# Six blocks in one kernel: tables of the opening on GpSimd, a recurrence on state differences, softmax sums on pairs of tiles

### What does this kernel compute?

```python
# block 1: attention over a 7x7 window, 4 heads of 32, with a relative bias
attn = softmax(q . k_window + bias);  x = x + wo @ (attn @ v_window) + bo
...
# block 5: attention over all 1024 positions, l2-normed q and k
sim = jnp.einsum('bihd,bjhd->bhij', q, k) * SCALE
attn = jax.nn.softmax(sim, axis=-1)
out = jnp.einsum('bhij,bjhd->bhid', attn, v)
...
# block 6: a recurrence over the 1024 positions
def step(yt, wx_t):
    yt = jax.nn.sigmoid(wx_t + yt @ Vt)
    return (yt, yt)
_, ys = jax.lax.scan(step, y0, jnp.swapaxes(Wx, 0, 1))
```

### What was edited?

- Block 1: GpSimd makes all four heads of `bt0`. VectorE makes `bias0` pattern by pattern, each ahead of the step that reads it first (the last one in step 2). The bias columns of q and k are made while the group statistics wait for TensorE and ScalarE. A dummy square root stands ahead of the first real one.
- Block 5: eight `p3` tiles in place of four. VectorE adds the tiles of two neighbouring steps into `s3`, and the matmuls with ones run once for such a pair; the last two steps have their own. The result is copied in two halves, and the division comes two steps later than before.
- Block 6: one full iteration stays. The five after it leave the PSUM tile as it is and add the product of the weights with the difference of the last two states (`dl`, fp32r, made by VectorE). The sum of the output is made in halves as the last states come, and the store is issued ahead of the test; the branch stores again if it is taken.
- Blocks 2 to 4: only some semaphores are replaced by others.

```diff
+P3 = 8
...
-        p3 = [l4(f"p3_{i}", [P, N]) for i in range(4)]
+        p3 = [l4(f"p3_{i}", [P, N]) for i in range(P3)]
+        s3 = l4("s3", [P, 2, 2, N])
...
+        dl = [l5(f"dl{i}", [P, N + 1], F32R) for i in range(2)]
+        sum5 = l5("sum5", [P, N])
+        cnt = l5("cnt", [P, 4])
...
-            sp.wait_ge(S("st"), STAGES)
-            sp.dma_start(img(out), st[:, :]).then_inc(S("store"), 16)
-            sp.wait_ge(S("store"), 16)
+            for a, c in enumerate(HALVES):
+                sp.wait_ge(S("rn_out"), a + 1)
+                sp.dma_start(img(out)[:, c], sum5[:, c]).then_inc(S("store"), 16)
+            sp.wait_ge(S("store"), 32)
...
-                for h in range(2, HEADS):
+                for h in range(HEADS):
...
+            def l3_sums(j):
+                if j % (NB // 2) == 0 and j:
+                    pe.wait_ge(S("l3_oe"), 2 * (j // (NB // 2)))
+                for h in range(HEADS):
+                    if h % 2 == 0:
+                        pe.wait_ge(S("l3_add"), 2 * j + h // 2 + 1)
+                    i = mm(pp[2][D3 * h:D3 * h + D3, HALF:N], one3[:, :], s3[:, j % 2, h // 2, h % 2 * HALF:h % 2 * HALF + HALF],
+                           start=(j % (NB // 2) == 0), stop=(j % (NB // 2) == NB // 2 - 1))
+                i.then_inc(S("l3_sum"), 1)
             for u in range(len(Q3) // 2):
                 b, a, k, _ = Q3[2 * u]
                 for p in (2 * u + 2, 2 * u + 3):
@@ -985,14 +1001,19 @@
                     l3_item(STEP3[u])
                 pe.wait_ge(S("l3_exp"), 2 * u + 2)
                 if k == 0 and u:
-                    pe.wait_ge(S("l3_oe"), u // NB)
-                for o, one in ((0, False), (HALF, True)):
-                    for h in range(HEADS):
-                        w = one3[:, :] if one else v3[:, b, k, D3 * h:D3 * h + D3]
-                        i = mm(pp[2][D3 * h:D3 * h + D3, o:o + HALF], w, p3[(2 * u + h // 2) % 4][:, h % 2 * HALF:h % 2 * HALF + HALF],
-                               start=(k == 0), stop=(k == NB - 1))
+                    pe.wait_ge(S("l3_oe"), 2 * (u // NB) - 1)
+                for h in range(HEADS):
+                    i = mm(pp[2][D3 * h:D3 * h + D3, 0:HALF], v3[:, b, k, D3 * h:D3 * h + D3], p3[(2 * u + h // 2) % P3][:, h % 2 * HALF:h % 2 * HALF + HALF],
+                           start=(k == 0), stop=(k == NB - 1))
                 i.then_inc(S("l3_pv"), 1)
+                if k % 2 == 0 and u:
+                    l3_sums(u // 2 - 1)
+            for k in range(2):
+                for h in range(HEADS):
+                    i = mm(pp[2][D3 * h:D3 * h + D3, HALF:N], one3[:, :], p3[(len(Q3) - 4 + 2 * k + h // 2) % P3][:, h % 2 * HALF:h % 2 * HALF + HALF],
+                           start=False, stop=(k == 1))
+            i.then_inc(S("l3_sum"), 1)
...
-            for n in range(ROUGH + FULL):
+            for n in range(ROUGH + 1):
                 for c in range(2):
                     o = pp[2 + n % 2][:, c * HALF:(c + 1) * HALF]
-                    if n >= ROUGH:
+                    if n == ROUGH:
                         mm(o, idr[:, :], wxl[:, c * HALF:(c + 1) * HALF], start=True, stop=False)
                     mm(o, idr[:, :], wxh[:, c * HALF:(c + 1) * HALF], start=(n < ROUGH), stop=False)
                     pe.wait_ge(S("rn_y"), 2 * n + c + 1)
@@ -1054,8 +1075,13 @@
                     else:
                         i = mm(o, SM("vt"), yf[n % 2][:, c * HALF:(c + 1) * HALF], start=False, stop=True)
                     i.then_inc(S("rn_p"), 1)
+            for n in range(ROUGH + 1, ROUGH + FULL):
+                for c in range(2):
+                    pe.wait_ge(S("rn_d"), 2 * (n - ROUGH - 1) + c + 1)
+                    mm(pp[2 + ROUGH % 2][:, c * HALF:(c + 1) * HALF], vtr[:, :], dl[n % 2][:, c * HALF:(c + 1) * HALF], start=False, stop=True,
+                       skip_group_check=True).then_inc(S("rn_p"), 1)
             pe.wait_ge(S("rn_cnt"), 1)
-            mm(pp[0][0:1, 0:1], cnt[:, 0:1], one5[:, :], start=True, stop=True).then_inc(S("rn_sum"), 1)
+            mm(pp[0][0:1, 0:1], cnt[:, 3:4], one5[:, :], start=True, stop=True).then_inc(S("rn_sum"), 1)
...
+            A_(tiny[:, 43:44], tiny[:, 40:41], ACT.Sqrt)
             group_stats(0)
...
-                if p >= 4:
-                    act.wait_ge(S("l3_pv"), p // 2 - 1)
-                A_(p3[p % 4][:, :], ring[p % 2][:, :], ACT.Exp).then_inc(S("l3_exp"), 1)
+                if p >= P3:
+                    act.wait_ge(S("l3_pv"), (p - P3) // 2 + 1)
+                    act.wait_ge(S("l3_add"), 2 * ((p - P3) // 4) + p % 2 + 1)
+                A_(p3[p % P3][:, :], ring[p % 2][:, :], ACT.Exp).then_inc(S("l3_exp"), 1)
...
+            A_(tiny[:, 43:44], tiny[:, 40:41], ACT.Sigmoid)
...
+            def qk_bias():
+                dve.wait_ge(S("ld_vec"), 32)
+                link(nv.tensor_copy(bqk0[:, 1, :], K("krow").broadcast_to([P, 2])))
+                for h in range(2):
+                    r = slice(C * h, C * h + D0)
+                    nv.tensor_scalar(bqk0[r, 0, :], vec[r, VEC["bq0"][0] + h:VEC["bq0"][1]:2], float(D0) ** -0.5, None, ALU.mult)
+                    last = nv.tensor_copy(bqk0[r, 1, :], vec[r, VEC["bk0"][0] + h:VEC["bk0"][1]:2])
+                last.then_inc(S("w_scale"), 1)
+                dve.wait_ge(S("w_scale"), 1)
...
+                if n == 0:
+                    qk_bias()
...
-            link(nv.memset(bqk0[:, 0, :], 0.0))
-            link(nv.tensor_copy(bqk0[:, 1, :], K("krow").broadcast_to([P, 2])))
-            for h in range(2):
-                r = slice(C * h, C * h + D0)
-                link(nv.tensor_scalar(bqk0[r, 0, :], vec[r, VEC["bq0"][0] + h:VEC["bq0"][1]:2], float(D0) ** -0.5, None, ALU.mult))
-                last = nv.tensor_copy(bqk0[r, 1, :], vec[r, VEC["bk0"][0] + h:VEC["bk0"][1]:2])
-                if h:
-                    last.then_inc(S("w_scale"), 1)
-                else:
-                    link(last)
             dve.wait_ge(S("ld_rel"), 16 * (QROWS + 1))
-            for i in (0, 1, NB - 1):
+            dve.wait_ge(S("l0_mem"), 4)
+            def l0_bias_q(i):
                 n = KEYS0[i][1] - KEYS0[i][0]
-                last = nv.tensor_tensor(bias0[:, :, PAT_Q[i]:PAT_Q[i] + n, :], bc(mask0[:, PAT_Q[i]:PAT_Q[i] + n, :], 1, HEADS), band_q(0, HEADS, i), ALU.add)
-            link(last)
-            dve.wait_ge(S("l0_wb"), 1)
-            nv.tensor_scalar(tiny[:, 30:30 + HEADS], pp[3][:, 8:8 + HEADS], V("bo"), None, ALU.add).then_inc(S("l0_bias"), 1)
-            dve.wait_ge(S("l0_bias"), 1)
-            dve.wait_ge(S("l0_mem"), 4)
+                link(nv.tensor_tensor(bias0[:, :, PAT_Q[i]:PAT_Q[i] + n, :], bc(mask0[:, PAT_Q[i]:PAT_Q[i] + n, :], 1, HEADS), band_q(0, HEADS, i), ALU.add))
...
+                if g < 2:
+                    l0_bias_q(g)
                 if g < G0:
                     l0_max(g)
-                if g < LAG0:
-                    for j in ((0, 1), (2, NB - 2), (NB - 1,))[g]:
-                        if j == 0:
-                            dve.wait_ge(S("ld_maskk"), 16)
-                        n = QRYS0[j][1] - QRYS0[j][0]
-                        last = nv.tensor_tensor(bt0[:, 0:2, PAT_K[j]:PAT_K[j] + n, :], bc(mask0[:, PAT_Q_ROWS + PAT_K[j]:PAT_Q_ROWS + PAT_K[j] + n, :], 1, 2), band_k(rel0, 0, 2, j), ALU.add)
-                    link(last)
+                if g == 2:
+                    l0_bias_q(NB - 1)
+                    dve.wait_ge(S("l0_wb"), 1)
+                    nv.tensor_scalar(tiny[:, 30:30 + HEADS], pp[3][:, 8:8 + HEADS], V("bo"), None, ALU.add).then_inc(S("l0_bias"), 1)
+                    dve.wait_ge(S("l0_bias"), 1)
...
+            def l3_add(j):
+                for hp in range(2):
+                    dve.wait_ge(S("l3_exp"), 4 * j + 3 + hp)
+                    if j >= 2:
+                        dve.wait_ge(S("l3_sum"), j - 1)
+                    nv.tensor_tensor(s3[:, j % 2, hp, :], p3[(4 * j + hp) % P3][:, :], p3[(4 * j + 2 + hp) % P3][:, :], ALU.add).then_inc(S("l3_add"), 1)
+            def l3_take(g):
+                dve.wait_ge(S("l3_pv"), NB * (g + 1))
+                if g:
+                    dve.wait_ge(S("l3_o"), g)
+                nv.tensor_copy(oe3[:, 0:HALF], pp[2][:, 0:HALF]).then_inc(S("l3_oe"), 1)
+                dve.wait_ge(S("l3_sum"), NB // 2 * (g + 1))
+                nv.tensor_copy(oe3[:, HALF:N], pp[2][:, HALF:N]).then_inc(S("l3_oe"), 1)
+            def l3_divide(g):
+                b, a = divmod(g, 2)
+                dve.wait_ge(S("l3_oe"), 2 * g + 2)
+                link(nv.reciprocal(oe3[:, HALF:N], oe3[:, HALF:N]))
+                nv.tensor_tensor(o3[:, b, a * HALF:(a + 1) * HALF], oe3[:, 0:HALF], oe3[:, HALF:N], ALU.mult).then_inc(S("l3_o"), 1)
             for u in range(len(Q3) // 2):
                 if u in STEP3:
                     l3_lo(STEP3[u])
+                if u % 2 and u != len(Q3) // 2 - 1:
+                    l3_add(u // 2)
```

(86 more changed lines are left out.)

### What did one profiled run look like?

The page is one execution under the profiler, slowest core; times in us unless marked ns, Lnnn a source line. Parts: engine busy times, 40 slices in busy tenths (PEclk is TensorE's granted clock), DMA queues, the critical chain, the costliest instruction groups (busy, mean ns, idle before and its releaser), DMA issues.

```text
span 755.6 us, 9532 instructions
## 1 busy us (share of the span) xinstructions
PE 631.1 (84%) x3870; PEld 417.4 (55%) x3870; DVE 343.1 (45%) x642; ACT 339.6 (45%) x530; POOL 28.0 (4%) x28
## 2 busy tenths in 40 slices
PE   2999996495976898999899999999677999994394
PEld 2655543252464444446799999999553433331252
DVE  5955887684037233225544444441564353204503
ACT  2356444210025888982433333330275675661262
POOL 1900000100010000000000000000000000000000
PEclk9679999598866999996799999999897999997587
DMA  8030000582040000000001111110000000000000
GB/s 290 5 122 2 1 1 1 244 280 96 0 165 0 0 1 0 1 1 1 0 30 56 56 57 57 56 29 1 1 0 1 1 1 1 1 1 3 0 1 28
DMA packets 9841, 30.08 MB, mean 40 GB/s; under 512 B 1728, under 2 KB 2496, under 8 KB 9536
## 3 DMA queue, kind: packets, MB, share of 16 engines
q1 hardware_dynamic: 8784, 28.11, 10.7%
q10 hardware_dynamic: 1008, 1.30, 0.6%
HBM read 28.88 MB, written 0.52 MB: 39 GB/s over the span
## 4 chain that ended last, share of the span: by engine, by line
PE 71%; DVE 17%; ACT 7%; issue 4%; DMA 2%; DVEq 0%; ACTq 0%
PE pp L914 9%; PE pp L907 8%; PE pp L993 7%; PE pp L975 4%; PE pp L704 4%; PE pp L775 3%; PE pp L712 2%; PE pp L878 2%; PE pp L782 2%; PE pp L605 2%; PE pp L879 2%; PE pp L626 2%; DVE q L1759 2%; PE pp L651 2%; PE pp L765 2%
## 5 line engine op out<-in xcount | busy, mean ns | idle before, releaser
L1308 ACT ACTIVATE p<-pp 128x1024 f32<-128x1024 f32 x64 | 62.0, 1021 | 38.6 <-PE pp L975 38.6
L1701 DVE TENSOR_TENSOR wbl<-pp,wbh 128x512 fp32r<-128x512 f32 x64 | 39.8, 683 | 82.4 <-ACT wbh L1267 82.4
L1267 ACT ACTIVATE wbh<-pp 128x512 fp32r<-128x512 f32 x64 | 33.4, 601 | 93.2 <-PE pp L879 93.1
L975 PE MATMUL pp<-q,k 128*128 128x512 f32 x128 | 40.1, 436 | 6.9 <-DVE k L1759 6.7
L1213 ACT ACTIVATE g<-pp 128x1024 f32<-128x1024 f32 (+3 forms) x48 | 39.3, 819 | 13.8 <-PE pp L775 8.5
L914 PE MATMUL pp<-wbh,tzh 128*128 128x256 f32 (+1 forms) x192 | 43.2, 279 | 0.0
L914 PE MATMUL pp<-wbl,tzh 128*128 128x256 f32 (+1 forms) x192 | 43.2, 279 | 0.0
L559 PE MATMUL pp<-xst,wl 128*128 128x512 f32 x68 | 34.9, 514 | 9.5 <-DVE one L1728 3.8
L975 PEld LDWEIGHTS pp<-q,k 128*128 128x128 f32 x128 | 22.3, 196 | 36.5 <-ACT p L1308 19.0
L914 PE MATMUL pp<-wbh,tzl 128*128 128x256 f32 (+1 forms) x192 | 42.4, 275 | 0.0
L1660 DVE TENSOR_TENSOR g<-g,cst 128x256 f32<-128x256 f32 x32 | 13.5, 426 | 63.0 <-ACT g L1221 62.9
(11 more groups left out here) (318 smaller groups left out, 1361.1 us busy)
## 6 DMA issues: line engine op xcount, KB each, us to landing
spec<-in_spec SPq DMA_DIRECT2D x16, 576.0 KB, 5.0
mraw<-in_mix SPq DMA_DIRECT2D x1, 4480.0 KB, 13.3
tz<-in_phi SPq DMA_DIRECT2D x16, 256.5 KB, 3.6
tz<-in_phi SPq DMA_DIRECT2D x16, 256.0 KB, 3.1
wraw<-in_proj SPq DMA_DIRECT2D x1, 1312.0 KB, 14.1
cst<-in_cst SPq DMA_DIRECT2D x1, 971.5 KB, 11.5
relp<-in_posw SPq DMA_DIRECT2D x1, 960.0 KB, 4.5
mask<-in_mask ACTq DMA_DIRECT2D x1, 736.0 KB, 9.8
```

Source lines behind the costliest of these rows:

```text
L975: i = mm(ring[p % 2][:, h * HALF:(h + 1) * HALF], k3[:, g, k * P:k * P + P], q3[:, g, a * HALF:(a + 1) * HALF], start=True, stop=True)
L1308: A_(p3[p % 4][:, :], ring[p % 2][:, :], ACT.Exp).then_inc(S("l3_exp"), 1)
L1701: nv.tensor_tensor(wbl[kc % 2][:, n, :, :, :].rearrange("p n a k e -> p (n a k e)"), banks[q % 4], wbh[kc % 2][:, n, :, :, :].bitcast(F32) ...
```

### What were the times without the change?

| | us |
|---|---|
| median time of three runs | 756.5 |
| time of the profiled execution | 757.39 |
| its span | 755.6 |
| TensorE busy | 631.1 (84%) |
| VectorE busy | 343.1 (45%) |
| ScalarE busy | 339.6 (45%) |
| GpSimd busy | 28.0 (4%) |
| load of ScalarE's table ahead of the first square root, in the chain | 8.77 to 10.05 |
| VectorE's bias columns for q and k (lines 1403 to 1408) | 17.10 to 20.16 |
| first matmul of the first scores, in the chain | 23.98 |
| row maxima of step 3, start | 42.67 |
| granted TensorE clock from 30 to 50 us | 0.55 |
| granted TensorE clock from 590 to 680 us | 1.00 |
| last sigmoid of the recurrence, start | 744.60 |
| store issued | 752.60 |

### Faster or slower?

Run time went down by 3.3%.

The changed kernel took 731.5 us, the median of four runs (729.67 to 734.84), against 757.4 us (755.07 to 758.79, four runs) for the kernel before beside it: a ratio of 0.9665, with a 95% interval from 0.9636 to 0.9694, or 25.9 us less. The profiled execution took 730.44 us, with a span of 728.6 us (755.6 before, 27.0 us less).

A forecast was written before the change was run, and what follows sets the result against it. TensorE was taken to bound the touched stages, except the opening (VectorE) and the end (test ahead of the store). Gains of 9.5 + 12.5 + 4 + 5 = 31 us took 756.5 to 725.5 us, between 718 and 735.

The forecast's parts named there:

- block 5: Block 5: fifteen of 32 sets of ones matmuls go, 14.5 us; the gain was taken as 12.5 us.
- the opening: Opening: table additions of 3.81 and 5.09 us leave VectorE's path between row maxima of steps 0 to 2; gain 9.5 us.
- what matmuls at the low clock would fill: Opening: matmuls at the low clock fill part of the gap left between the row maxima; no separate size given.
- a step without sums: Block 5: a step of 2.98 us falls to about 2.1 to 2.2 us, held by scores, exp and two score tiles.
- nearly full: Block 5: VectorE gets 30 additions of about 1.24 us and is nearly full in the stage's first half.
- Block 6: Block 6: ten half iterations become a loop of matmul, sigmoid, subtraction and hand-overs; 4 us less.
- The ring of matmul, sigmoid and subtraction: Block 6: the loop takes 1.7 to 1.9 us for both halves, against 2.64 for a full iteration.
- The end: After block 6: about 2 us instead of 7.4 stand ahead of the store, the test runs beside the transfer; 5 us less.
- The strongest way to the other side: Block 5: TensorE waits, its clock halves, a 2.5 us step becomes 5.0, kernel about 802 us; chance of slower 0.02.

### Why was the prediction right?

It forecast 725.5 us, with 718 to 735 as the range; 731.5 us came. Direction and range were right; the gain of 31 us was 5 too large, and the order of the gains was wrong: block 5 was to give the most (12.5 us, ahead of 9.5 for the opening), and the opening did. That the total came near is in part luck: in the profiles block 5 and the recurrence gave 5.7 us less than forecast, the norm behind block 5 took 2.2 us more, and the opening, the end and blocks 2 to 4 gave 3.7 us more.

**The main cause of the gain is the opening.** The steps of block 1 were held by VectorE, which made two of four heads of the tables between the row maxima. With those two heads put back on VectorE, and nothing else, the kernel took 741.2 us instead of 731.5, which is about 10 of the 25.9 us. The first square root, the bias columns and the spread of the first table had no run of their own; with the two heads back, the profile showed 2.1 us for the three.

The prediction took 9.5 us for the whole opening: 8.9 us of table additions gone, 3 us of bias columns, 1.3 us of table load and fewer `bias0` additions ahead of the first maxima, less what matmuls at the low clock would fill. The row maxima of step 3 indeed start 9.4 us earlier (33.23 against 42.67 us), and block 2 10.9 us earlier. The last 1.5 us come behind step 3, where the kernel before still ran at 0.50 of TensorE's clock until 46 us and the changed one at 1.00 from 34 us; they are less than the 4.4 us by which that mark moves among profiles with the same opening. In the kernel before, TensorE was granted 0.55 of its clock from 30 to 50 us; in the changed one:

```profile
15.00:33.00 18.00, 16.47 (x93) 12.44 (x93) 9.72 (x30) 10.12 (x19) 17.04 (x20) 0.91 0.16 67
33.00:42.00 9.00, 8.15 (x58) 4.47 (x54) 6.51 (x24) 6.17 (x13) 8.49 (x3) 1.00 0.01 3
```

These are stretches (us, then busy time and instructions of TensorE, its weight loads, VectorE, ScalarE and GpSimd, then the granted clock): 0.91 and 1.00 of 2.4 GHz. The waits for the tables had cost clock as well: with the two heads back on VectorE, TensorE did nothing from 26 to 30 us and was granted 0.60 from 30 to 50 us, against 0.94 in the changed kernel.

**Block 5: mechanism right, 4 us too much.** It was predicted that a step without sums would fall to 2.1 to 2.2 us; it takes 2.12. The 12.5 us became 8.4. The term that was missing is TensorE's wait for the pair additions: VectorE was called nearly full but not priced. With the additions left out, block 5 took 106.4 us, with them 109.8, before 118.2, so without them the gain would have been 11.8 us, near the forecast. A second term was missing too: the step with sums grew from 2.98 to 3.16 us, since TensorE comes to the second score tile before ScalarE has left it (the matmuls wait 0.34 us for it). A pair takes 5.28 us instead of 5.96, which for 15 pairs is 10.2 us by this estimate; the 1.6 us between that and the 11.8 come from elsewhere in the stage, and no run shows from where.

In total even less shows: with block 5 put back alone the kernel took 735.6 us, 4.1 us more. Its profile had block 5 at 118.6 us, 8.8 more, but a norm behind block 5 of 14.7 us, the changed kernel's 17.1, with TensorE at 0.50 of its clock for longer (to about 674 us, 5 us into the output matmuls, against some 4 us with block 5 put back and 3 us in the kernel before). Both lengths occur in kernels that are alike there. The page "TensorE: Matmul & The Clock Gate" of the Trainium skill, section "What's actually happening", says that the hardware's watch on TensorE's activity runs on its own time and does not start with the kernel; the two lengths agree with that, and no run here shows the cause.

**Block 6: 4 us were 2.4.** The ring of matmul, sigmoid and subtraction was taken at 1.7 to 1.9 us. It took 1.91 us at full clock and 2.21 us once the clock had fallen, where a full iteration took 2.64. The step that failed is that the sum had no term for the clock: in full iterations TensorE had no idle time and kept 1.00; in the ring it waits 0.8 us per iteration, and from 716 us on it was granted 0.50 (about 0.3 us more in each of four iterations, 1.2 of the missing 1.6 us):

```profile
716.00:720.00 4.00, 2.45 (x4) 0.86 (x3) 2.17 (x5) 2.39 (x4) 0.00 (x0) 0.50 0.00 0
```

With filler matmuls in those waits the clock stayed at 1.00 and the iteration at 1.92 us. With the full iterations back the kernel took 734.1 us, 2.6 us more, within the noise; the 2.4 us are those of the profiles, 14.52 against 12.08 us for the five iterations.

**The end: 5 us were 5.5,** 2.8 of them from the store ahead of the test (8.3 us from the last sigmoid to the end with the test first, 5.5 now). The prediction gave it all to the reordering; half of it is the test's own shorter form. By the medians the early store gives 1.0 us, which the noise does not separate from nothing. That the sum of 5 us came out is luck: one term was too large, the other missing.

**Blocks 2 to 4** were given nothing and show 1.8 us in the profiles (425.0 to 423.2); the seven profiles of kernels with the new semaphores lie between 422.8 and 424.2 us, and no run tells semaphores from the clock there.

Put back one at a time, the tables, block 5, the full iterations and the old order of test and store cost 9.7, 4.1, 2.6 and 1.0 us by the medians, 17.4 of the 25.9. The other 8.5 us are not assigned by a run; the three small changes of the opening and the shorter test had none, and the length of the norm behind block 5 moves by 2 us from profile to profile.

The strongest way to the other side, a clock at half throughout block 5 with 802 us, did not come: TensorE is busy 9.3 to 10 us of every 10 between 610 and 660 us and was granted 1.00.

### What carries over to other kernels?

Look at what the off-path engines do at the time, not only at the total: an addition of VectorE with both inputs in SBUF took 3.05 us instead of 0.88 beside one of GpSimd's long SBUF operations, so such work belongs on one of the two, and into a stretch where the other is quiet or reads PSUM. When a change takes matmuls away in favour of a helper engine, price the wait for the helper and what the idle TensorE does to its clock; here the first took back 3.4 of the 11.8 us of block 5's gain and the second 1.2 us (4 x 0.3) of the recurrence's. And a gain measured at one place can vanish in the total for a reason at another one: compare stretches as well as medians.

### What did the runs show of the hardware that was not expected?

VectorE's additions from SBUF were held up while GpSimd worked on SBUF. In the kernel before, two additions of the same shape, 128x704, took 0.88 us (37.13 to 38.01 us, after GpSimd's last operation) and 3.05 us. GpSimd's timeline of that kernel and VectorE's, 30.5 to 31 us:

```profile
27.41 2.77 POOL L537 CAST wh<-wraw 128x2624 fp32r<-128x2624 f32 x1
30.26 6.26 POOL L539 TENSOR_TENSOR wl<-wraw,wh 128x2624 fp32r<-128x2624 f32 x1
```

```profile
27.87 3.05 DVE L1475 TENSOR_TENSOR bt<-mask,rel 128x704 f32<-128x704 f32 x1
```

The slow one starts inside GpSimd's cast and ends at 30.92 us, 0.74 us after the cast ends (30.18). The row maxima, which read one input from PSUM, took 0.49 us beside GpSimd and without it. The page "SBUF — State Buffer" of the Trainium skill, section "Who interferes with whom", says that a VectorE instruction with two SBUF inputs contends with a GpSimd instruction that reads SBUF, and its section "SBUF: two separate sides" that whichever starts first holds the shared ports for the whole instruction; the trace agrees: the addition, 0.88 us long by itself, began 0.46 us after the cast and ended 0.74 us behind it.

The same code between block 5 and block 6 took 14.7 to 14.9 us in four profiles and 16.8 to 17.4 us in four others, by when TensorE's clock came back to full: in the short ones within 4 us of the first output matmul, in the long ones only 4 to 6 us after it. The same holds in the opening, where the changed kernel's code from 30 to 38 us was granted 1.00 in one profile and 0.50 in another, and reached block 2 at 135.6 and at 137.5 us.

Between the last instruction that block 5's output matmuls need (VectorE's division, done at 664.15 us) and these matmuls (668.96 us) lie 4.8 us in which no engine computes, in the kernel before as well (685.32 to 690.10). The code there has a wait, the load of a flag and a branch that is not entered; no run shows which of them takes the time. The four timed runs of the changed kernel spread over 5.2 us.
